# Two transformer layers on one core: three operands turned by SyncE's transfers in place of TensorE

### What is the reference?

```python
sh_a, sc_a, g_a, sh_m, sc_m, g_m = split(silu(c) @ Wa + ba)   # six rows of 144 for each sequence
h = layernorm(x) * (1 + sc_a) + sh_a
q, k, v = split(h @ Wqkv + bqkv)                # 16 heads of 9
p = softmax(mask(q @ k.T / 3))                  # 128 x 128 for each head
x = x + g_a * ((p @ v) @ Wp + bp)
h = layernorm(x) * (1 + sc_m) + sh_m
x = x + g_m * (act(h @ W1 + b1) @ W2 + b2)
```

### What was edited?

The transposes of h, of q and k, and of q with its maximum leave TensorE, and the copies out of the banks leave ScalarE and VectorE. In their place SyncE issues transposing transfers from `h_cat` to `hT` and from `qk_cat` to `qkT`, inside on-chip memory: in each turn one of 128x768 float16 for h (192 KB) twice, two of 128x1024 (256 KB each), and two of 128x512 (128 KB each). That makes 96 transfers in the program, all in SyncE's queue, which also issues the loads at the start and the stores of the output. The three blocks of `h_cat` are now 128 columns wide each (they were 108 or 112), so the bulk of the h products has 128 rows in place of 112. New strings order the stages, and SyncE has one of its own. The attention products, the softmax and the hidden layer's products stay as they are.

```diff
-REST = 32
+REST = 16
+HI_MAIN, LO_MAIN = 128, 256
+CAT = 3 * 128
-        hT = each("hT", [MAIN, 3, TOK], F16)
+        hT = each("hT", [128, 2, 3, T], F16)
...
+            def turn(t):                                   # SyncE
+                def turn_h(k):
+                    sp.wait_ge(edge_ok[s], at(n, 4, 2 * k + 2))
+                    sp.wait_ge(norm_ok[s], norm(n, k, LO))
+                    sp.dma_start(hT[s][:, :, :, :].rearrange("p b c t -> p (b c) t"),
+                                 h_cat[s][:, :, :].rearrange("p b c -> p (b c)"), transpose=True).then_inc(turned_ok[s], 16)
+                turn_h(0)
+                yield
+                sp.wait_ge(qk_dup[s], at(n, 2, 2))
+                sp.wait_ge(qk_lo[s], at(n, 2, 2))
+                for b in range(2):
+                    sp.dma_start(qkT[s][:, b, :, :], qk_cat[s][:, b, :, :].rearrange("p h e -> p (h e)"),
+                                 transpose=True).then_inc((turned_ok, turned1_ok)[b][s], 16)
+                yield
+                for b in range(2):
+                    sp.wait_ge(mneg_ok[s], at(n, 2, b + 1))
+                    sp.dma_start(qkT[s][:, b, 0:NG, :], qk_cat[s][:, b, 0:H, :].rearrange("p h e -> p (h e)"),
+                                 transpose=True).then_inc((turned_ok, turned1_ok)[b][s], 16)
+                    yield
+                turn_h(1)
+                yield
...
-                def h_rows(what):                          # ScalarE; VectorE has the same for the second sequence
-                    act.wait_ge(turned_ps[s], turned(n, what, 0))
-                    src = ps[s][0:MAIN, 0, 0:192].bitcast(F16).rearrange("p (c t) -> p c t", c=3)
-                    nc.scalar.copy(hT[s][:, :, 0:T], src).then_inc(turned_sb[s][0], 1)
-                act.wait_ge(turned_ps[s], turned(n, QK, 0))
-                nc.scalar.copy(qkT[s][:, 0, :, :].rearrange("p c t -> p (c t)"),
-                               ps[s][:, 0, :].bitcast(F16)).then_inc(turned_sb[s][0], 1)
-                act.wait_ge(turned_ps[s], turned(n, Q_MAX, 0))
-                nc.scalar.copy(qkT[s][:, 0, 0:NG, :].rearrange("p c t -> p (c t)"),
-                               ps[s][:, 0, 0:256].bitcast(F16)).then_inc(turned_sb[s][0], 1)
...
-                        nc.tensor.transpose(dst[0:MAIN, 0, :], h_cat[s][:, b, HI_MAIN:LO_MAIN], ident16[:, :])
-                        nc.tensor.transpose(dst[0:MAIN, 1, :], h_cat[s][:, b, LO_MAIN:CAT], ident16[:, :])
-                        nc.tensor.transpose(dst[0:MAIN, 2, :], h_cat[s][:, b, 0:MAIN],
-                                            ident16[:, :]).then_inc(turned_ps[s], 1)
...
+                pe.wait_ge(turned_ok[s], turned(n, H_ATT))
...
                 for u in range(HALVES):
+                    if u == 2:
+                        pe.wait_ge(turned1_ok[s], turned1(n, QK))
                     if u == 0:
-                        pe.wait_ge(turned_sb[s][0], moved(n, QK))
-                        pe.wait_ge(turned_sb[s][1], moved(n, QK))
+                        pe.wait_ge(turned_ok[s], turned(n, QK))
```

More of the change, by code:

```diff
@@ L29 @@
 HALVES = 4
-PAD = 4
-REST = 32
+REST = 16
 MAIN = D - REST
[L36 to L39, removed]
+EDGE0 = 64
+DUP_EDGE, LO_EDGE, HI_EDGE = EDGE0 + REST, EDGE0 + 2 * REST, EDGE0 + 3 * REST
+HI_MAIN, LO_MAIN = 128, 256
+CAT = 3 * 128
 WS = 16.0
@@ L55 @@
 ORDER = {
[L56 to L70, removed]
+    "SP": ("x02103210302x323xx1x10x2434641647667575073456758a8bax68b85baa19b8999cbcab99fce2fce7dff8ede5dd4c7"
+           "ef4deaffcc56edd"),
@@ new lines @@
+    "POOL": ("x00122103321300002x22332033001112122043432346161163771755544466677437868aa78bbab558588859988a8b9"
+             "b5ba84baac9c9b9b9baca6a99b9ff81aeef9beddd2cccfeefeafdd7defc9efdd0c"),
+    "ACT": ("xxx021xxxx0321300002020323002323201313221100201x334223214161313367111445xx0474644664624566747667"
+            "777464774766867a775585b5a555b55888855588988ab8ab9ba8885ababbac9bb99b9aac999a9bbb9aa1fa99ae9fecd4"
+            "ccccdf9cffefecfcef6ee3dcedffdeedd8bdfecd7dcccdeefffdedfded"),
+    "DVE": ("x0xx0021x1221303320100230213232331001x0102020xx3322220x44343332161461614141463477761665675544777"
+            "5474664456x65776675747758868aaa7b8bba85588b5855a5bababab58989988889989c9b9b2ccababbbca9a9aa919c3"
+            "9b9fffaace0e6efc9c7dfef49ddfefedecedcdddcff5cceecfeefdxdeeffddddfecddc8efb"),
@@ L71 @@
+    "PE": ("x012xxxx3021003021020320302301203200320130023012322012331232132100213003143122232411611331434643"
+           "471114614654676463446446744675764766746766576756774774477574756668670a7757585ba55585585b8x55858a"
+           "8b8a8b8a5b5ab5588a89b8888ba9bab88a9889cba9bb9ab9ab5b9b9aba9ac9a99a99b99b6cb9baafaac99e89fc29cefc"
+           "fdcfcecfcedfccefcefdecfdecffdec7deffedcfeedfeedfedaefddbecddcddcd9cdeeffeff1cddded4dfe"),
 }
@@ L88, in norm, with turned, turned1 @@
     return at(n, 2 * LO, k * LO + step)
[L91 to L98, removed]
+def turned(n, what):
+    return at(n, 4 * 16, 16 * (what + 1))
+def turned1(n, what):
+    return at(n, 2 * 16, 16 * what)
 def wait(eng, sem, value):
@@ L141, in two_layer_kernel @@
         selc = sb("selc", [MREP, B], F32)
-        edge_sb = sb("edge_sb", [3 * EDGE, 1], F32)
+        edge_sb = sb("edge_sb", [128, 1], F32)
         minus_half = sb("minus_half", [128, 2], F32)
@@ L148, in two_layer_kernel @@
         raw_edge = sb("raw_edge", [MAIN, COLS], F32)
-        edge_t = sb("edge_t", [3 * EDGE, COLS], F16)
+        edge_t = sb("edge_t", [128, COLS], F16)
         x_all = sb("x_all", [128, B, D], F32)
@@ L204, in two_layer_kernel @@
         norm_ok, rstd_ok, edge_ok = streams(sem, "norm_ok"), streams(sem, "rstd_ok"), streams(sem, "edge_ok")
-        turned_ps = streams(sem, "turned_ps")
-        turned_sb = [[sem(f"turned_sb{s}{b}") for b in range(2)] for s in range(STREAMS)]
+        turned_ok, turned1_ok = streams(sem, "turned_ok"), streams(sem, "turned1_ok")
         qkv_ps = streams(sem, "qkv_ps")
@@ L232, in rows @@
                 sp.dma_start(x_all[:, r0:r1, :], x[r0:r1, :, :].rearrange("b t d -> t b d")).then_inc(x_in[n], 16)
[L234 to L254, removed]
-                s, n = t % STREAMS, t // STREAMS
+            def startup():
+                sp.dma_start(c_sb[:, :, :], c_rep).then_inc(c_in, 16)
+                ada(0, 0)
+                sp.dma_start(selc[:, :], batch_sel).then_inc(sel_in, 16)
+                sp.dma_start(edge_sb[:, :], edge_mask).then_inc(const_in, 16)
+                rows(0, 0, 2)
+                raw(0, 0)
+                rows(1, 2, 8)
+                ada(0, 1)
+                ada(1, 0)
+                ada(1, 1)
+                raw(0, 1)
+                yield
+                sp.dma_start(wp_sb[0][:, :, :], w_proj[0]).then_inc(wp_in[0], 16)
+                sp.dma_start(w2_sb[0][:, :, :], w_fc2[0]).then_inc(wp_in[0], 16)
+                yield
+                rows(2, 8, B)
+                yield
+                sp.dma_start(wp_sb[1][:, :, :], w_proj[1]).then_inc(wp_in[1], 16)
+                sp.dma_start(w2_sb[1][:, :, :], w_fc2[1]).then_inc(wp_in[1], 16)
+                yield
+                for p in range(2):
+                    sp.wait_ge(w_ok[0][p], 2)
+                    raw(1, p)
+                    yield
@@ new lines, in turn @@
+            def turn(t):
+                s, n = t % STREAMS, t // STREAMS
+                r0 = first_row(t)
+                def turn_h(k):
[4 more added lines that the diff above has]
+                turn_h(0)
+                yield
+                sp.wait_ge(qk_dup[s], at(n, 2, 2))
[3 more added lines that the diff above has]
+                                 transpose=True).then_inc((turned_ok, turned1_ok)[b][s], 16)
+                yield
+                for b in range(2):
+                    sp.wait_ge(mneg_ok[s], at(n, 2, b + 1))
+                    sp.dma_start(qkT[s][:, b, 0:NG, :], qk_cat[s][:, b, 0:H, :].rearrange("p h e -> p (h e)"),
+                                 transpose=True).then_inc((turned_ok, turned1_ok)[b][s], 16)
+                    yield
+                turn_h(1)
+                yield
@@ L256, in _ @@
                 if n % 2 == 1:
-                    r0 = first_row(t)
                     sp.wait_ge(x_ok[s], at(n, 2, 2))
@@ L260, in _ @@
                                  x_all[:, r0:r0 + 2, :]).then_inc(y_stored, 16)
+                    yield
+            run(ORDER.get("SP", ""), startup(), turn)
             sp.wait_ge(y_stored, 16 * PAIRS)
@@ L294, in again @@
                     pool.wait_ge(norm_ok[s], norm(n, k, HI))
-                    hi = h_cat[s][:, :, HI_EDGE:HI_MAIN]
-                    nc.gpsimd.tensor_tensor(h_cat[s][:, :, LO_EDGE:2 * EDGE], ln[s][:, :, 0:REST], hi,
+                    hi = h_cat[s][:, :, HI_EDGE:HI_EDGE + REST]
+                    nc.gpsimd.tensor_tensor(h_cat[s][:, :, LO_EDGE:LO_EDGE + REST], ln[s][:, :, 0:REST], hi,
                                             ALU.subtract).then_inc(edge_ok[s], 1)
```

(82 more changed lines are left out.)

### What did one profiled run look like?

One profiled execution on the slowest core, in us unless ns is written; L12 is line 12 of the kernel. 1 busy time (PEld: TensorE's weight loads), 2 busy tenths in 40 slices (PEclk: granted clock), 3 DMA queues, 4 the chain that ended last, 5 costly groups with the idle time before them and its releaser, 6 DMA issues.

```text
span 358.9 us, 9311 instructions
## 1 busy us (share of the span) xinstructions
PE 315.2 (88%) x3840; PEld 222.7 (62%) x3856; DVE 246.6 (69%) x646; ACT 214.1 (60%) x341; POOL 127.6 (36%) x242
## 2 busy tenths in 40 slices
PE   3894968997999698999999889999699999889995
PEld 0332536675777376677777647577466778667874
DVE  3769796728745975888675976787647587876540
ACT  3354356861696357769874447543956856687711
POOL 5211143815363222222342255523744234202240
PEclk9999699999899588999999989999879999999998
DMA  6922000000000000000100000000000000000001
GB/s 176 267 64 59 0 2 3 3 2 2 1 2 2 0 2 2 3 2 2 36 2 2 17 18 2 2 2 1 3 2 2 2 3 2 17 4 2 2 0 51
DMA packets 6818, 6.84 MB, mean 19 GB/s; under 512 B 648, under 2 KB 6072, under 8 KB 6776
## 3 DMA queue, kind: packets, MB, share of 16 engines
q1 hardware_dynamic: 6776, 6.24, 6.5%
HBM read 5.06 MB, written 1.18 MB: 17 GB/s over the span
## 4 chain that ended last, share of the span: by engine, by line
PE 63%; DVE 17%; ACT 9%; issue 5%; POOL 3%; DMA 1%; POOLq 0%; SPq 0%; DVEq 0%
PE ps L781 10%; PE ps L792 10%; PE ps L739 8%; DVE mx L572 7%; PE ps L675 6%; PE ps L763 4%; ACT probs L414 3%; PE ps L747 3%; PE ps L684 3%; PE ps L703 3%; PE ps L621 3%; PE ps L650 3%; PE ps L727 3%; PE ps L698 2%; PE ps L712 2%
## 5 line engine op out<-in xcount | busy, mean ns | idle before, releaser
L572 DVE TENSOR_REDUCE mx<-ps 128x8 f32<-128x1024 f32 x64 | 77.3, 1214 | 17.4 <-PE ps L703 17.2
L414 ACT ACTIVATE probs<-ps 128x1024 f32<-128x1024 f32 x64 | 65.7, 1033 | 16.1 <-PE ps L727 15.8
L302 POOL TENSOR_TENSOR x_all<-x_all,ln 128x288 f32<-128x288 f32 x32 | 25.3, 792 | 63.5 <-DVE ln L547 63.2
L319 POOL TENSOR_SCALAR_AFFINE_SELECT probs<-probs 128x1024 f32<-128x1024 f32 x32 | 34.8, 1092 | 29.0 <-ACT probs L414 28.6
L781 PE MATMUL ps<-hT,w 112*128 112x256 f16 (+1 forms) x320 | 43.6, 286 | 1.4 <-DVE hT L540 1.2
L296 POOL TENSOR_TENSOR h_cat<-ln,h_cat 128x64 f16<-128x64 f32 x32 | 16.3, 510 | 69.4 <-DVE h_cat L532 69.4
L792 PE MATMUL ps<-w_sb,probs 128*128 128x144 f32 x256 | 38.1, 292 | 0.1
L781 PEld LDWEIGHTS ps<-hT,w 112*128 112x128 f16 (+1 forms) x320 | 30.9, 103 | 10.5 <-issue 3.5
L547 DVE TENSOR_TENSOR ln<-ps,gate 128x288 f32<-128x288 f32 x32 | 14.5, 454 | 31.9 <-PE ps L792 21.4
L792 PEld LDWEIGHTS ps<-w_sb,probs 128*128 128x128 f32 x256 | 33.4, 189 | 3.0 <-ACT probs L435 1.4
L675 PE MATMUL ps<-w,hT 112*128 112x432 f16 (+1 forms) x128 | 29.7, 375 | 4.8 <-DVE hT L540 4.6
(11 more groups left out here) (80 smaller groups left out, 609.1 us busy)
## 6 DMA issues: line engine op xcount, KB each, us to landing
out_dram<-x_all SPq DMA_DIRECT2D x8, 144.0 KB, 2.0
wa_sb<-w_ada_dram SPq DMA_DIRECT2D x4, 270.0 KB, 6.4
w_sb<-w_fc_dram SPq DMA_DIRECT2D x2, 360.0 KB, 8.2
x_all<-x_dram SPq DMA_DIRECT2D x1, 576.0 KB, 9.8
raw_main<-w_main_dram SPq DMA_DIRECT2D x2, 252.0 KB, 4.8
raw_edge<-w_edge_dram SPq DMA_DIRECT2D x2, 252.0 KB, 5.6
x_all<-x_dram SPq DMA_DIRECT2D x1, 432.0 KB, 5.4
raw_main<-w_main_dram SPq DMA_DIRECT2D x2, 189.0 KB, 5.1
```

The source lines that it names most:

```text
L302: nc.gpsimd.tensor_tensor(x_all[:, r0:r0 + 2, :], x_all[:, r0:r0 + 2, :], ln[s][:, :, :], ALU.add).then_inc(x_ok[s], 1)
L319: nc.gpsimd.affine_select(out=p, in_=p, compare_op=ALU.is_ge, fill=0.0, base=0, pattern=[[0, 2 * NG], [1, 128]], channel_multiplier=-1).th ...
L414: nc.scalar.activation(probs[s][:, b, j0:j0 + 2, :, :].rearrange("p j g q -> p (j g q)"), ps[s][:, :, :].rearrange("p i k -> p (i k)"), AC ...
L572: nc.vector.tensor_reduce(mx[s][:, b, j0:j0 + 2, :].rearrange("p j g -> p (j g)"), ps[s][:, :, :].rearrange("p i (g k) -> p (i g) k", g=NG ...
```

### What were the times without the change?

| what | before |
|---|---|
| median of 3 runs | 363.65 us (363.24 to 364.28) |
| the profiled execution's own time | 360.66 us |
| its span on the core | 358.9 us |
| TensorE busy (matmul) | 315.2 us, 88% |
| VectorE busy | 246.6 us, 69% |
| ScalarE busy | 214.1 us, 60% |
| GpSimd busy | 127.6 us, 36% |
| chain that ended last, by engine | PE 63%, DVE 17%, ACT 9%, issue 5%, POOL 3%, DMA 1% |
| TensorE busy in 40 slices, tenths | 3894968997999698999999889999699999889995 |
| granted TensorE clock, mean | 0.949 |

### Faster or slower?

Change in run time: +1.3%.

The changed kernel takes 365.62 us (median of 15 runs, 361.54 to 369.49) against 361.17 us for the kernel before (15 runs, 357.69 to 364.28): 1.0128 times the time before, with a 95% interval of 1.0097 to 1.0158. By that ratio it is slower by about 4.6 us. Ratios here leave out the executions that fell into a slower state, so they differ a little from the quotient of two medians.

The account below looks back on a forecast made before the run. The prediction took TensorE to bound the crowded part: some 40 us saved there, about 16 us given back at the start and end, net 24 us, so 364 - 24 = 340 us, with a range of 314 to 390 us.

Parts of the forecast that it names:

- the first one: On TensorE, which sets the pace where four streams overlap: the change takes 70.4 us of transposes away, 22% of its 315.2 us.
- The 70.4 us: Transposes leaving TensorE over the whole kernel, summed as 18.8 + 14.4 + 13.3 + 13.3 + 10.6 us.
- 20 us off: Stretch from 180 to 270 us: the transposes leaving TensorE are about 20 us of the 90.
- 40 us saved: Crowded part of 240 us: TensorE's 63 us of work per 90 fit in 74 or 75, saving some 40 us.
- 16 us given back by longer turns: At the start and the end, longer turns are bare of cover from other streams: about 16 us back.
- a fall of TensorE's busy share from 92 to 85%: Crowded stretch: four transfer waits per turn, 6 to 10 us more a turn, mostly covered, lower TensorE to about 85%.
- the estimate of 3 to 4 us with the waits: Each transposing transfer with its waits takes 3 to 4 us, against about 1.5 us for transposes and copy.
- The way to a slower kernel that was named: SyncE's queue: 96 transfers at 4 us each take 384 us, kernel about 400 us; slower by over 0.3%: chance 0.38.

### Why was the prediction wrong?

**The main cause of the measured outcome is a detail of the change that the prediction passed over.** Each h operand is multiplied in four products, three on whole blocks and one, the edge product, on a block of left-over channels. The edge product went from 108 to 64 of the array's rows, between products of 128 rows. The extract of the diff ahead doesn't show the line, and the sentence there that the hidden layer's products stay as they are doesn't hold for its first product:

```diff
-                terms = ((0, 0, MAIN), (0, 1, MAIN), (1, 0, MAIN), (2, 2, 3 * EDGE))
+                terms = ((1, 0, 0), (1, 1, 0), (2, 0, 0), (0, 2, EDGE0))
```

The last number of each bracket is the row where the product ends before (MAIN is 112, 3 * EDGE is 108) and the row where it begins, to end at 128, after (EDGE0 is 64). With that product alone put on 128 rows the changed kernel took 338.1 us in place of 365.6 us. In ratios to the kernel before it is 0.0732, or 26 us: without the 64-row products the change gains 22 us, with them it loses 4.6. About 20 us of it are read directly: at the full clock a run of 40 hidden-layer products took 6.51 us with the 64-row products and 4.61 us without, 0.19 us for each of 80 such groups of four, and the 32 groups of q, k and v cost 0.16 us each. The other 6 us aren't shown line by line; with them went the time at the lower clock level, 89 us and then 51 in the profiled executions. The same row count put into the kernel before, with its transposes, cost it 20.4 us in the one run of four whose mean clock was unchanged, and 31 us in the others. The rows show the mechanism: a weight load of 64 rows behind one of 128 or 112 stands 0.21 us, where loads of 112 and 108 rows follow each other without a gap. "TensorEngine Tiling (Array Packing)" of the Trainium skill says under Key Properties that a change of the tiling mode, not just of the tile, drains TensorE. The gap of 0.21 us fits that, if 64 rows count as another mode than 108, 112 and 128; the traces name no mode.

**The step that failed** is the first one: the prediction had the change remove 70.4 us of TensorE's work and add nothing to that engine. The change added 112 round trips between row counts in the h products, which cost 26 us with all that followed, and the prediction neither saw nor priced them. It took the h products as the section on the change describes them, unchanged but for 128 rows in place of 112.

**The 70.4 us were too large as well.** They are the sum of five groups' busy times, and where products of several groups run at the same time, that time is counted once for each group. Counted once, TensorE's busy time with the transposes of h in the kernel before is 18.4 us, not 14.4 + 13.3 + 13.3 = 41.0, and with those of q and k 29.5 us (time, busy time, products, clock):

```profile
0.00:359.00 359.00, 18.38 (x192) 0.95 0.07 19
0.00:359.00 359.00, 29.48 (x384) 0.95 0.07 19
```

That is 47.9 us in all. In the stretch from 180 to 270 us it is 4.6 and 7.8 us, where the prediction took 20 us off (22% of the 82.7 busy us would be 18.5). And even these hold the whole duration of the last product of a run, during which the next work already goes on. The timeline of the kernel before shows the transposes at their own pace, at the full clock:

```profile
289.43 0.22 PE L661 MATMUL ps<-ident,h_cat 128*112 128x128 f16 x1
289.49 0.22 PE L659 MATMUL ps<-ident,h_cat 128*112 128x128 f16 x1
289.54 0.22 PE L660 MATMUL ps<-ident,h_cat 128*112 128x128 f16 x1
289.60 0.22 PE L661 MATMUL ps<-ident,h_cat 128*112 128x128 f16 x1
```

Each lasts 0.22 us but the next starts 0.055 us later, so 576 of them would take about 32 us at that clock, by estimate.

**What held, and what was luck.** The net of the intended part came near: forecast 364 - 24 = 340 us, measured 338.1 us without the 64-row products. Its terms were forecast as 40 us saved and 16 us given back by longer turns. With the 64-row products and the transfers of 12 of the 16 turns both gone the kernel took 325.9 us, 0.9059 of before, so about 34 us are saved with the transfers of four turns still in it; those of the other 12 turns gave back 12 us of that (0.0337). That the terms came so near is in part luck. The 40 us were worked out from transposes priced at more than twice their pace, less a fall of TensorE's busy share from 92 to 85%; with the 64-row products gone the share was 79.0 of 90 us, 88%:

```profile
180.00:270.00 90.00, 78.98 (x891) 52.93 (x896) 61.18 (x157) 44.79 (x70) 42.17 (x71) 0.92 0.34 58
```

The two errors work against each other. The time from issue to landing was, in the median, 2.8 us for h, 3.2 us for q and k together and 2.5 us for q with its maximum, near the estimate of 3 to 4 us with the waits. The account in ratios: 1 - 0.0941 (transposes, copies and new order, with the transfers of four turns) + 0.0337 (transfers of 12 turns) + 0.0732 (64-row products) = 1.0128. The two costs add within the uncertainty of about 0.009 for each ratio: 0.9059 + 0.0732 = 0.9791 follows for the kernel with 64-row products and without those transfers, and 0.9783 was measured.

**The way to a slower kernel that was named** (96 transfers of 4 us, one behind another in SyncE's queue) did not set the time. Leaving out the transfers of 12 turns gained 12 us, and with the edge product on 128 rows the kernel takes 338.1 us with all 96 in it. The issue of one takes SyncE 1.2 to 1.3 us in the median, so the 96 take about 120 us of its time, by estimate, and not 384. One behind another they stood only in places, as from 128.0 to 136.4 us, where three of them and a fourth's landing lie on the last chain of the changed kernel.

What the new strings of orders and the copies taken from ScalarE and VectorE are worth was not tried apart; it is inside the 34 us.

### What carries over to other kernels?

Look at the row count of each product in a run of products, not only at how many there are: one of 64 rows among those of 128 cost 0.16 to 0.19 us each time, where the 256-column products around it start 0.11 us apart (40 in 4.61 us), and filling up to 128 rows with zeros was cheaper here. When work is taken off a pipelined engine, price it by the distance between starts (0.055 us here), not by the mean duration (0.23 us) or by a group's busy time. Moving the transposes to transfers was worth its latency in this kernel, together with the new orders: with four streams to cover about 3 us of landing time, 34 us saved stood against 12 us given back.

### What did the runs show of the hardware?

- A weight load of 64 rows that follows one of 112 or 128 rows comes after 0.21 us of idle time at the full clock, whether its rows begin at 0 or at 64, where the products have 256 columns; in the q, k, v products of 432 columns it comes after 0.36 us. Between 112 and 108 rows there is none. The kernel with the edge product on 128 rows shows two neighbours of this: a load of 64 columns behind those of 128 columns stands 0.21 us too, and loads of 65 rows, in float32, overlap the loads of 128 rows ahead of them (ended at 322.55 us) with no idle time. The first line is from the changed kernel, the others from that one:

```profile
178.68 0.09 PEld L659 LDWEIGHTS ps<-w,hT 64*128 64x128 f16 x1 [0.36 <-issue]
320.52 0.79 PEld L748 LDWEIGHTS ps<-hT,w 128*64 128x64 f16 x8 [0.21 <-issue]
322.48 0.32 PEld L759 LDWEIGHTS ps<-w_sb,ff_rest 65*128 65x128 f32 x2
```

- A transposing transfer inside on-chip memory lands, in the median, 2.8 us after its issue with 192 KB, 3.2 us with 256 KB and 2.5 us with 128 KB. A plain store of 144 KB took 2.0 us beside it.
- In the profiled executions the time at the lower clock level was shorter where either cost was gone: 89 us with 64-row products and transfers, 51 us without the former, 62 us without the transfers of 12 turns, 42 us without either, 37 us in the kernel before. Three of four runs of the kernel before with 64 rows had a mean clock of 0.913 and took 11 us longer than the fourth at 0.950.
